# 64-row products paired for the low part of x, Silu for the gate, and six down tiles decoded during the scans instead of five

### Which function is being tuned?

```python
x = x + mamba(ctx_1024, _layernorm(x), ...)       # 16 states, scanned over 512 tokens, 512 channels
...
gate = einsum('bsh,oh->bso', x, lut[gate_idx])    # x: layernorm of the new x, 512 wide; gate_idx 1376 x 512
up   = einsum('bsh,oh->bso', x, lut[up_idx])      # up_idx 1376 x 512
h    = silu(gate) * up
x    = x + einsum('bsh,oh->bso', h, lut[down_idx])   # down_idx 512 x 1376
```

### Which lines change?

- `xt_lo` meets the high part of the weights alone: a product of 64 rows in place of 128. The weight tiles of odd j are decoded with the high part on partitions 64 to 127 (the table gets a third part, and `side` picks which two are used). For two tiles j and j + 1 the 64-row products alternate, one on partitions 0 to 63 and the other on 64 to 127, into two PSUM banks. Tile 10 has no partner and keeps 128 rows.
- Of the tiles, the high products of both tiles of a pair come first, then the low ones of both, then two tiles of down products. The results lie in six PSUM banks in place of four.
- The gate is one Silu on ScalarE and one VectorE operation in place of a tanh and two.
- Six down tiles are decoded during the scans (28 steps) and five by the tree.

```diff
...
     KG = HID // HALF
     JT = -(-INTER // P)
     NH = 2 * JT
-    JD = 5
+    JD = 6
     NS = NH + JD
     TREE = JT - JD
     GRP = 2
...
         WARM_TURN = 8
         WARM_DT = 3
         GATING = 2
-        GU_BANK = (7, 0, 1, 2)
+        GU_BANK = (7, 0, 1, 2, 5, 6)
+        GU_RING = len(GU_BANK)
         OUT_BANK = (3, 4)
         TURN_BANK = (3, 4)
         DECAY_BANK = (5, 6, 7)
...
         IN_SCAN = 2
         SCAN_STEPS = [min(NS, IN_SCAN + (n * (NS - IN_SCAN)) // (DS - 1)) for n in range(DS + 1)]
         assert SCAN_STEPS[DS] == NS
-        GATES = ((0,), (1, 2), (3, 4), (5,), (6, 7), (8, 9), (10,))
+        GATES = ((0, 1), (2, 3), (4, 5), (6, 7), (8, 9), (10,))
         assert len(GATES) == TREE + 1 and [j for g in GATES for j in g] == list(range(JT))
 
         def early(n):
...
             pool.tensor_scalar(cb_half, vec[:, 0, :], 0.5, 1.0, ALU.mult, ALU.mult).then_inc(S["halves_ready"], 1)
             pool.wait_ge(S["proj_loaded"], 32)
             pool.tensor_scalar(xproj_sb[:], xproj_sb[:], 0.5, 1.0, ALU.mult, ALU.mult).then_inc(S["proj_half"], 1)
-            pool.wait_ge(S["lut_step"], 15)
-            pool.tensor_tensor(table[:].rearrange("p q (two c) -> p (q two) c", two=2),
-                               stripe[:, 0:HALF].unsqueeze(1).broadcast_to([P, 2 * PASSES, HALF]),
-                               lut_parts[:].rearrange("p q two -> p (q two)").unsqueeze(2)
-                               .broadcast_to([P, 2 * PASSES, HALF]), ALU.mult).then_inc(S["table_ready"], 1)
+            pool.wait_ge(S["lut_step"], 17)
+            pool.tensor_tensor(table[:].rearrange("p q (part c) -> p (q part) c", part=3),
+                               stripe[:, 0:HALF].unsqueeze(1).broadcast_to([P, 3 * PASSES, HALF]),
+                               lut_parts[:].rearrange("p q part -> p (q part)").unsqueeze(2)
+                               .broadcast_to([P, 3 * PASSES, HALF]), ALU.mult).then_inc(S["table_ready"], 1)
             pool.wait_ge(S["vec_ready"], 1)
             pool.tensor_scalar(d_half, vec[:, 2, :], 0.5, 1.0, ALU.mult, ALU.mult).then_inc(S["halves_ready"], 1)
 
...
                 if j == 0:
                     for i in range(4):
                         act.wait_ge(wd_placed[i], 64 * len(range(i, JD, 4)))
-                act.wait_ge(S["gu_ready"], j + 1)
+                act.wait_ge(S["gu_ready"], min(JT, 2 * (j // 2) + 2))
                 if j >= RING:
-                    act.wait_ge(S["q_ready"], j - RING + 1)
-                act.activation(g_tanh[0:r, j % RING, :], bank[GU_BANK[j % 4]][0:r, 0:TO], ACT.Tanh,
-                               scale=tanh_scale[0:r, :]).then_inc(S["tanh_ready"], 1)
+                    act.wait_ge(S["hs_ready"], j - RING + 1)
+                act.activation(g_silu[0:r, j % RING, :], bank[GU_BANK[j % GU_RING]][0:r, 0:TO], ACT.Silu,
+                               scale=silu_scale[0:r, :]).then_inc(S["silu_ready"], 1)
 
             def high_h(j):
                 r = rows(j)
                 act.wait_ge(S["hs_ready"], j + 1)
                 act.copy(h_hi[0:r, j, :], q_gate[0:r, j % RING, :]).then_inc(S["hhi_ready"], 1)
 
+            act.preload_act_table_set("silu_and_others")
             act.wait_ge(S["bit0_ready"], 1)
             act.wait_ge(S["ht_ready"], (DS - 2) * TT)
             for k in ACT_LINES:
...
 
             def gate(j):
                 r = rows(j)
-                dve.wait_ge(S["tanh_ready"], j + 1)
+                dve.wait_ge(S["silu_ready"], j + 1)
                 if j >= RING:
                     dve.wait_ge(S["hlo_ready"], j - RING + 1)
-                dve.scalar_tensor_tensor(q_gate[0:r, j % RING, :], g_tanh[0:r, j % RING, :], 1.0,
-                                         bank[GU_BANK[j % 4]][0:r, 0:TO], ALU.add, ALU.mult).then_inc(S["q_ready"], 1)
-                dve.wait_ge(S["q_ready"], j + 1)
-                dve.scalar_tensor_tensor(q_gate[0:r, j % RING, :], bank[GU_BANK[j % 4]][0:r, TO:2 * TO], 2.0 ** -42,
-                                         q_gate[0:r, j % RING, :], ALU.mult, ALU.mult).then_inc(S["hs_ready"], 1)
+                dve.scalar_tensor_tensor(q_gate[0:r, j % RING, :], bank[GU_BANK[j % GU_RING]][0:r, TO:2 * TO],
+                                         up_scale[0:r, :], g_silu[0:r, j % RING, :], ALU.mult, ALU.mult)\
+                    .then_inc(S["hs_ready"], 1)
 
             def low_h(j):
                 r = rows(j)
...
         @block.tensor
         def _(pe):
             def decode(s):
+                side = HALF if s < NH and (s // 2) % 2 else 0
                 for i, (c, w) in enumerate(units(s)):
                     k = unit_no(s) + i
                     if k >= 3:
...
                             pe.wait_ge(S["table_ready"], 1)
                         both = plane[:, s % 2, q, c:c + w].bitcast(F8).rearrange("p (n two) -> p n two", two=2)
                         for b in range(2):
-                            m = pe.matmul(bank[DEC_BANK[k % 3]][:, 0:w], table[:, b * PLANES + q, :], both[:, :, b],
+                            m = pe.matmul(bank[DEC_BANK[k % 3]][:, 0:w], table[:, b * PLANES + q, side:side + P], both[:, :, b],
                                           start=(q == 0 and b == 0), stop=(q == PLANES - 1 and b == 1))
                     m.then_inc(S["unit_ready"], 1)
 
...
                     if tt == TT - 1:
                         m.then_inc(S["xnt_ready"], 1)
 
-            def gate_up(j):
-                r = rows(j)
+            def gu_part(j, part):
+                return bank[GU_BANK[j % GU_RING]][0:rows(j), part * TO:(part + 1) * TO]
+
+            def gu_weights(j, part, g, side):
+                c = gu_col(2 * j + part) + g * rows(j)
+                return w_gu[side, c:c + rows(j)]
+
+            def high_x(j):
                 if j == 0:
                     pe.wait_ge(S["unit_copied"], unit_no(NS))
-                if j >= 4:
-                    pe.wait_ge(S["hs_ready"], j - 3)
+                if j >= GU_RING:
+                    pe.wait_ge(S["hs_ready"], j - GU_RING + 1)
                 for part in range(2):
-                    c0 = gu_col(2 * j + part)
-                    both = ((xt_hi, S["xhi_ready"]), (xt_lo, S["xlo_ready"]))
-                    if j == 0 and part == 0:
-                        order = [(g, i) for i in range(2) for g in range(KG)]
-                    else:
-                        order = [(g, i) for g in range(KG) for i in range(2)]
-                    for k, (g, i) in enumerate(order):
-                        v, ready = both[i]
+                    for g in range(KG):
                         if j == 0 and part == 0:
-                            pe.wait_ge(ready, g // 2 + 1)
-                        m = pe.matmul(bank[GU_BANK[j % 4]][0:r, part * TO:(part + 1) * TO],
-                                      w_gu[:, c0 + g * r:c0 + (g + 1) * r], v[:, g, :],
-                                      start=(k == 0), stop=(k == 2 * KG - 1))
-                m.then_inc(S["gu_ready"], 1)
+                            pe.wait_ge(S["xhi_ready"], g // 2 + 1)
+                        pe.matmul(gu_part(j, part), gu_weights(j, part, g, slice(0, P)), xt_hi[:, g, :],
+                                  start=(part == 0 and g == 0), stop=False, skip_group_check=True)
+
+            def low_x(js):
+                for part in range(2):
+                    for g in range(KG):
+                        if js[0] == 0 and part == 0:
+                            pe.wait_ge(S["xlo_ready"], g // 2 + 1)
+                        for i, j in enumerate(js):
+                            side = slice(0, P) if len(js) == 1 else slice(i * HALF, (i + 1) * HALF)
+                            m = pe.matmul(gu_part(j, part), gu_weights(j, part, g, side), xt_lo[side, g, :],
+                                          start=False, stop=(g == KG - 1), skip_group_check=True)
+                            if part == 1 and g == KG - 1:
+                                m.then_inc(S["gu_ready"], 1)
 
             def down(j, tt):
                 r = rows(j)
...
                     for i in range(4):
                         pe.wait_ge(wd_placed[i], 64 * len(range(i, JD, 4)))
 
-            for j in range(JT):
-                gate_up(j)
-                if j >= 4:
-                    down_waits(j - 4)
-                    for tt in range(TT):
-                        down(j - 4, tt)
+            for j0 in range(0, JT, 2):
+                js = range(j0, min(j0 + 2, JT))
+                for j in js:
+                    high_x(j)
+                low_x(js)
+                for j in range(j0 - 4, j0 - 2):
+                    if j >= 0:
+                        down_waits(j)
+                        for tt in range(TT):
+                            down(j, tt)
             for tt in range(TT):
-                for j in range(JT - 4, JT):
+                for j in range(JT - 3, JT):
                     if tt == 0:
                         down_waits(j)
```

(27 more changed lines are left out.)

### Where does the old version spend its time?

One profiled execution on the slowest core, in us unless ns is written; L12 is line 12 of the kernel. 1 busy time (PEld: TensorE's weight loads), 2 busy tenths in 40 slices (PEclk: granted clock), 3 DMA queues, 4 the chain that ended last, 5 costly groups with the idle time before them and its releaser, 6 DMA issues. The chain is left out here.

```text
span 227.6 us, 3187 instructions; the slowest of 8 cores (223.5 to 227.6 us)
## 1 busy us (share of the span) xinstructions
PE 203.8 (90%) x1089; PEld 114.9 (51%) x1089; DVE 195.6 (86%) x329; ACT 172.7 (76%) x279; POOL 104.6 (46%) x60
## 2 busy tenths in 40 slices
PE   7997999999996999799979874997398999999994
PEld 2442336545453544354445542454156887777861
DVE  0696969998969998999898899699999999999923
ACT  2157786999899799979997997485946988895210
POOL 0420176766893957696768738808010222022200
PEclk9999958999999999999999999799769999999999
DMA  5577094488999299598798996475100000000002
GB/s 117 126 236 297 24 215 159 112 165 259 163 337 225 94 274 257 112 277 242 155 243 203 213 211 134 84 170 155 35 0 4 0 1 3 0 3 0 0 3 94
DMA packets 13825, 30.72 MB, mean 135 GB/s; under 512 B 3656, under 2 KB 5328, under 8 KB 13808
## 3 DMA queue, kind: packets, MB, share of 16 engines
q1 hardware_dynamic: 9904, 22.71, 33.3%
q0 software_dynamic: 2016, 7.60, 18.4%
q10 hardware_dynamic: 1888, 0.19, 0.8%
HBM read 22.60 MB, written 0.56 MB: 102 GB/s over the span
## 5 line engine op out<-in xcount | busy, mean ns | idle before, releaser
L882 PE MATMUL bank<-plane,table 128*128 128x512 fp8e4 (+1 forms) x432 | 98.7, 387 | 2.0 <-DVE plane L668 2.0
L358 POOL TENSOR_TENSOR h<-du,b_rows 128x2048 f32<-128x2048 f32 x15 | 68.8, 4587 | 33.3 <-DVE plane L668 26.6
L728 DVE TENSOR_TENSOR_SCAN h<-bank,h 128x512 f32<-128x512 f32 x64 | 73.9, 1205 | 9.1 <-ACT bank L452 9.1
L882 PEld LDWEIGHTS bank<-plane,table 128*128 128x128 f16 x432 | 43.2, 100 | 51.3 <-issue 8.0
L452 ACT ACTIVATE bank<-delta,neg_a 128x512 f32<-128x512 f32 x64 | 41.9, 697 | 0.0
L668 DVE TENSOR_SCALAR plane<-idx_s 128x1024 uint16<-128x1024 uint16 (+1 forms) x108 | 40.0, 435 | 2.0 <-ACT idx_s L442 2.0
L999 PE MATMUL bank<-xt_lo,w_gu 128*128 128x256 f16 (+1 forms) x176 | 38.6, 273 | 0.5 <-DVE xt_lo L845 0.4
L999 PE MATMUL bank<-xt_hi,w_gu 128*128 128x256 f16 (+1 forms) x176 | 38.6, 273 | 0.3
L558 ACT ACTIVATE pair<-bit,lut_s,lut_d 128x512 f32<-128x512 int16 x42 | 30.7, 804 | 1.3 <-DVE bit L745 1.3
L442 ACT ACTIVATE idx_s<-idx_in,code_bias 128x1024 uint16<-128x1024 int32 (+1 forms) x27 | 31.0, 1149 | 0.4 <-DMA idx_in<-in_idx_gu 0.4
L425 ACT CAST w_gu<-bank 128x512 f16<-128x512 f32 (+1 forms) x44 | 24.4, 587 | 6.3 <-PE bank L882 6.1
(11 more groups left out here) (110 smaller groups left out, 182.6 us busy)
## 6 DMA issues: line engine op xcount, KB each, us to landing
idx_in<-in_idx_gu SPq DMA_DIRECT2D x20, 512.0 KB, 5.8
b_rows<-b_scratch SPq DMA_DIRECT2D x7, 512.0 KB, 6.5
acc_d<-y_part POOLq DMA_DIRECT2D x7, 512.0 KB, 6.3
z_t<-y_part POOLq DMA_DIRECT2D x6, 512.0 KB, 6.8
idx_in<-in_idx_dn SPq DMA_DIRECT2D x10, 256.0 KB, 6.6
wd<-xg_sb SPq DMA_DIRECT2D x20, 64.0 KB, 2.0
xg_sb<-in_x_gate SPq DMA_DIRECT2D x1, 1024.0 KB, 13.2
idx_d<-in_idx_dn POOLq DMA_DIRECT2D x1, 768.0 KB, 10.3
```

The lines of the kernel that those rows point to most:

```text
L358: pool.tensor_tensor(h[:, n % HSLOTS], du[:], b_rows[:, g % 2, n % GRP:n % GRP + 1, :].to_broadcast([P, ET, L]), ALU.mult).then_inc(S["db_ ...
L728: dve.tensor_tensor_scan(h[:, n % HSLOTS, et, :], decay_bank(n, et)[:], h[:, n % HSLOTS, et, :], 0.0, ALU.mult, ALU.add).then_inc(S["scan_ ...
L882: m = pe.matmul(bank[DEC_BANK[k % 3]][:, 0:w], table[:, b * PLANES + q, :], both[:, :, b], start=(q == 0 and b == 0), stop=(q == PLANES - ...
```

### How long did it take before?

| what | value |
|---|---|
| time, median of 3 runs (lowest to highest) | 229.36 us (228.55 to 230.53) |
| the profiled execution's own time | 229.36 us |
| its span on the slowest core | 227.6 us |
| spans of the 8 cores | 223.5 to 227.6 us |
| granted TensorE clock, mean of a core | 0.961 to 0.977 |
| TensorE busy | 203.8 us (90%) |
| VectorE busy | 195.6 us (86%) |
| ScalarE busy | 172.7 us (76%) |
| GpSimd busy | 104.6 us (46%) |

### Did it help?

New time over old: 0.9685, so faster.

| kernel | median us (lowest to highest) | ratio to the kernel before, 95% interval |
|---|---|---|
| before, same chip | 229.94 (228.55 to 231.85) | 1 |
| changed | 222.81 (222.15 to 223.54) | 0.9685 (0.9603 to 0.9767) |

The change makes the kernel faster by 3.2%, 7.1 us. The profiled execution took 223.54 us; its slowest core has a span of 221.8 us, the others 215.6 to 219.7 us.

A forecast was written before the change was run, and what follows sets the result against it. TensorE was taken to set the end of the last stage, VectorE nearly as full. The terms summed 229.4 - 8.8 - 1.7 + 2.8 + 1.7 = 223.4 us; the forecast was 223.5 us, range 219.5 to 229.0.

The forecast's parts named there:

- 80 products vanish from TensorE's path, 8.8 us: Last stage, gate and up products: 80 pairs stand for 160 products at 0.110 us each, taking 8.8 us off the path.
- The waits for xt_lo are filled, 1.7 us: Last stage: low products move behind two tiles' high products, filling TensorE's waits for xt_lo, about 1.7 us less.
- VectorE stays just behind TensorE: Last stage: VectorE loses one tree tile, 4.75 us of predicated copies, and a gate operation per tile, so stays behind TensorE.
- The cheaper gate: Last stage: VectorE loses a gate operation per tile, counted beside the tree tile; no separate size given.
- The sixth down tile decoded during the scans costs 2.8 us: During the scans: one more decoded tile, a step costing TensorE 3.7 us with little slack, counted as +2.8 us.
- 1.7 us for incomplete overlap and VectorE as the limit: Last stage: +1.7 us for halves that do not overlap fully and for VectorE becoming the limit for moments.
- The rival, in which the halves or their weight loads run one after the other: Low-product pairs run serially: the 8.8 us shrink to 0 to 1.6, time 229 to 232 us; no separate chance given.

### Why was the prediction right?

The prediction was 223.5 us (219.5 to 229.0); the measured time is 222.81 us. **The main cause is the pairing: two 64-row products on the two halves of the array run at once.** In the changed kernel 32 low products (those of `xt_lo`, for two tiles) take 1.85 us, in the kernel with 128-row low products in the same order 3.49 us, and the same 64-row products one tile after the other 3.18 us; with that order alone undone the kernel took 228.89 us, 0.990 of the time before, where the changed one takes 0.9685. "The last stage" is the stretch from the first gate product to the residual add, 54.90 us before and 45.95 us after (core 0).

- *80 products vanish from TensorE's path, 8.8 us.* Right. The last stage with 128-row low products is 53.61 us, the changed one 45.95: 7.66 us. The 80 starts at 0.109 us are 8.7 us, and five sets lose about 0.21 us each at the change between 64 and 128 rows (1.85 for 16 x 0.109 = 1.74 us, and 3.60 or 2.70 us behind it for 3.49 or 2.59): 8.7 - 1.06 = 7.66. The Trainium skill, in TensorEngine Tiling (Array Packing), Key Properties, says that changing the tiling mode drains TensorE and that different tiles can load and multiply in parallel. The trace agrees with both: about 0.11 us are lost at each border, and two products start 3 ns apart, the next two 106 ns behind.
- *The waits for xt_lo are filled, 1.7 us.* Right in kind, somewhat too large: the new order with its six banks is worth 54.90 - 53.61 = 1.29 us.
- *VectorE stays just behind TensorE.* Right, and it hangs on the tree tile alone (a down tile that is decoded behind the scans by VectorE's predicated copies). One tile less takes 3.8 us of these copies off VectorE (28.5 to 24.7), 4.75 were counted. With six such tiles and the rest of the change the last stage is 4.4 us longer, 50.33 us, TensorE waits 2.57 us for VectorE, and its last twelve products then take 4.47 us (core 1) at a fallen clock. The cheaper gate, which the prediction counted beside it, was not needed: with a tanh and two VectorE operations the stage is 45.95 us to the digit. Of 4.2 us that Silu takes off VectorE (9.1 to 4.9) the longer copies give back about 2 (24.6 us of predicated copies in the changed kernel, 22.7 with tanh, both core 0).
- *The sixth down tile decoded during the scans costs 2.8 us.* The last stage started 2.2 us later, near the 2.8, but for another reason: this is the step that was mis-sized, and that its size fitted is luck. The prediction charged TensorE's busy time for the one tile and put nothing to the table for the decoding, which grew from two parts to three.
  - The tile is cheaper than counted. Alone, added to the kernel before, it costs 0.2% (-0.1 to 0.5%), about 0.5 us, and the first gate product starts 0.85 us later; with pairs, tanh and the three-part table in both kernels the start moves by 1.6 us (168.7 to 170.3); with Silu in both, the kernel with 27 steps even starts 1.8 us later than the one with 28 (171.5 and 169.7). The 27 steps before had a hidden loss: GpSimd's product of a late state had to wait for a transfer that landed 7.1 to 8.1 us after its issue on six of eight cores (8.6 to 10.9 us on all eight in the kernel with Silu and 27 steps). It then fell on VectorE's plane operations, one of which took 1.65 to 2.77 us for 0.41 otherwise. The page before shows it in the decode products' row, where TensorE stood idle for 2.0 us until `plane` was made (0.0 after). With 28 steps the transfer is issued earlier against its use, and no plane operation of that kernel takes over 0.53 us.
  - The table is dearer than nothing. GpSimd builds it in 2.76 us instead of 1.90, VectorE's first convolution step beside it ends only when GpSimd's does (3.04 us for 1.76, core 1), and the first scan starts at 35.2 us instead of 34.4 (means over the cores; 35.2 to 36.2 in all six kernels with three parts, 34.4 in both with two). With 27 steps the kernel with three parts starts the last stage 1.2 us later than the one with two (168.7 for 167.5), with 28 steps 1.9 us later (170.3 for 168.4), tanh in all four.
  - These are means of single executions. Among four kernels with the same steps and the same table the start differs by 1.4 us, so the split between tile and table is rough.
- *1.7 us for incomplete overlap and VectorE as the limit.* 1.06 us were lost, all at the changes of rows; no wait for VectorE stands on the chain.

So the sum is 229.9 - 7.66 - 1.29 + 2.2 = 223.2 us, against 222.81. The rival, in which the halves or their weight loads run one after the other (229 to 232 us), is refuted by the 1.85 us for 32 products. Their 32 weight loads take 92 to 97 ns each and fit into 1.64 us, so the loads of the two halves overlap too.

The parts are not additive. The pairs with neither relief of VectorE (six tree tiles, tanh) bring 1.4% (0.9864); the sixth decoded tile alone brings nothing (1.0021); both together bring 3.1% with tanh (0.9693) and 3.15% with Silu.

### What carries over to other kernels?

Where an operand needs only half the rows of the array, alternate the products of two independent outputs between the two halves and into two banks: each pair then costs one product, and about 0.2 us are lost around each block of them, so make the blocks long. Before TensorE's path is shortened, look how full the next engine is, and move work off it in the same step: here a tree tile had to go, while a cheaper gate formula bought nothing. A step added to a schedule can cost less than its busy time when it moves two engines' operations apart, so before you cost it look in the trace for single operations far over their median, and for the late transfer behind them. And price everything that a change makes larger, the tables built at the start too: here the larger table cost about as much as the step.

### What did the runs show of the hardware?

- Some VectorE operations that meet one of GpSimd's do not slow down, they wait it out. An operation that makes bit planes (0.41 us) took 3.67 us and ended 0.3 us behind GpSimd's 4.51 us product; a predicated copy of 2.46 us took 3.16 when it began 0.84 us before the end of GpSimd's; VectorE's convolution operation ended 0.28 us behind GpSimd's table. GpSimd waits likewise: its operation of 1.16 us took 4.35 when it began 0.03 us ahead of a 2.46 us copy (core 1 of the changed kernel). The scans do not wait: they take 1.20 us both inside GpSimd's products and outside. The Trainium skill, in SBUF — State Buffer, SBUF: two separate sides, says that GpSimd and VectorE, the latter in its two-port modes or with two inputs in SBUF, take a shared pair of ports by an exclusive lock for a whole instruction; these durations agree.
- Overlap on the two halves needs no strict alternation: with 16 products on one half followed by 16 on the other, four starts around the border lay 8 to 20 ns behind the one before, and the set took 3.18 us for 3.49.
- After a wait of 2.57 us TensorE's last twelve products ran in 4.47 us in place of 2.59. The first three start 0.22 us apart, most of the rest 0.43 us: in that stretch the clock was for the greater part at the lower of its two levels, 1.2 GHz, as the mean granted clock of 0.62 shows (five down tiles decoded during the scans, pairs and Silu, core 1; the row gives the stretch, its us, the busy us of PE, PEld, DVE, ACT and POOL, the granted clock, the DMA share and GB/s):

```profile
218.90:223.37 4.47, 4.45 (x12) 1.47 (x12) 0.88 (x2) 0.00 (x0) 0.00 (x0) 0.62 0.15 59
```
